# Latent attention's pair step in another order, with the second batch's value product moved into the next step

**Profile.** The page is one execution under the profiler, slowest core; times in us unless marked ns, Lnnn a source line. Parts: engine busy times, 40 slices in busy tenths (PEclk is TensorE's granted clock), DMA queues, the critical chain, the costliest instruction groups (busy, mean ns, idle before and its releaser), DMA issues.

```text
span 1482.6 us, 52033 instructions
## 1 busy us (share of the span) xinstructions
PE 1220.4 (82%) x19272; PEld 814.2 (55%) x19272; DVE 1199.2 (81%) x3130; ACT 997.8 (67%) x1912; POOL 783.1 (53%) x1252
## 2 busy tenths in 40 slices
PE   4877777786688888888888888886899968899887
PEld 2555555554466666666767766765455543333333
DVE  3778787777489999998888888885477869999999
ACT  2777777776578887778888888885444435555555
POOL 3676676762236666665434434435233326666666
PEclk9899999999599999999999999999899979999999
DMA  7100000000000000000000000000000000000000
GB/s 168 54 2 2 2 3 2 3 2 2 1 3 4 3 2 3 3 3 9 17 13 16 16 13 16 16 9 3 0 1 0 0 1 15 16 16 16 16 16 20
DMA packets 25696, 18.80 MB, mean 13 GB/s; under 512 B 3888, under 2 KB 22816, under 8 KB 25504
## 3 DMA queue, kind: packets, MB, share of 16 engines
q1 hardware_dynamic: 25504, 16.00, 4.1%
HBM read 11.80 MB, written 4.19 MB: 11 GB/s over the span
## 4 chain that ended last, share of the span: by engine, by line
DVE 27%; PE 25%; issue 20%; POOL 13%; ACT 12%; DVEq 1%; ACTq 1%; SPq 0%; DMA 0%; POOLq 0%
DVE negm L708 6%; DVE V L1246 5%; PE SS L945 4%; PE B L967 4%; POOL xn L445 3%; PE PB L567 3%; POOL Y L434 3%; DVE QK L764 3%; PE SS L502 2%; DVE V L1216 2%; POOL rstd L450 2%; DVE st6c L774 2%; PE PB L570 1%; PE PB L260 1%; ACT T L635 1%
## 5 line engine op out<-in xcount | busy, mean ns | idle before, releaser
L708 DVE TENSOR_REDUCE negm<-SS 128x8 bf16<-128x1024 f32 (+1 forms) x256 | 304.3, 1189 | 45.2 <-PE SS L502 41.7
L838 POOL TENSOR_TENSOR r<-r,mvc 128x256 f32<-128x256 f32 x64 | 39.2, 612 | 227.5 <-DVE mvc L790 227.5
L510 PE MATMUL SS<-mT,sel 32*128 32x128 bf16 (+1 forms) x2048 | 151.0, 223 | 1.0 <-ACT T L635 0.9
L514 PE MATMUL SS<-QKT 32*128 32x128 f16 (+1 forms) x2048 | 143.8, 216 | 0.0
L1170 PE MATMUL SS<-w_e,P 128*128 128x512 f32 x256 | 121.5, 619 | 16.5 <-DVE V L1246 15.4
L1203 POOL TENSOR_TENSOR P<-P 128x512 f32<-128x512 f32 x64 | 82.2, 1284 | 86.2 <-ACT P L1187 86.2
L502 PE MATMUL SS<-QKT 32*128 32x128 f16 (+1 forms) x2048 | 101.3, 217 | 27.3 <-DVE negm L708 10.4
L514 PEld LDWEIGHTS SS<-QKT 32*128 32x128 f16 (+1 forms) x2048 | 110.1, 112 | 0.0
L510 PEld LDWEIGHTS SS<-mT,sel 32*128 32x128 bf16 (+1 forms) x2048 | 106.3, 111 | 1.9 <-ACT T L635 1.7
L502 PEld LDWEIGHTS SS<-QKT 32*128 32x128 f16 x2048 | 71.7, 93 | 56.1 <-DVE negm L708 43.4
L1170 PEld LDWEIGHTS SS<-w_e,P 128*128 128x128 f32 x256 | 47.5, 195 | 87.2 <-issue 49.9
(11 more groups left out here) (221 smaller groups left out, 3850.1 us busy)
## 6 DMA issues: line engine op xcount, KB each, us to landing
out_dram<-O SPq DMA_DIRECT2D x64, 64.0 KB, 1.5
cx<-in_ctx SPq DMA_DIRECT2D x32, 120.0 KB, 2.2
mask_rows<-in_mask_Bx1xS2x_bk SPq DMA_DIRECT2D x1, 960.0 KB, 12.6
w_f<-in_L_xattn_ffW SPq DMA_DIRECT2D x2, 256.0 KB, 3.4
X<-in_x SPq DMA_DIRECT2D x1, 256.0 KB, 2.9
gb<-in_L_xattn_g SPq DMA_DIRECT2D x3, 64.0 KB, 6.4
gb<-in_L_xattn_b SPq DMA_DIRECT2D x3, 64.0 KB, 6.6
id<-in_c_ident SPq DMA_DIRECT2D x1, 64.0 KB, 2.4
```

The source lines that it names most:

```text
L510: pe.matmul(SS[0:nkt, 2 + j % 2, h, :], sel[r, NG * bt + h, 0:nkt], mT[r, :], start=True, stop=False)
L514: mm = pe.matmul(SS[0:nkt, 2 + j % 2, h, :], QKT[r, p, bt, 1, h, 0:nkt], QKT[r, p, bt, 0, h, :], start=False, stop=True)
L708: v.tensor_reduce(negm[:, 2 * u:2 * u + 2, NG * b:NG * b + NG], SS[:, 0:2, :, 0:nk], AX, ALU.max, negate=True).then_inc(pa["max"].sem, 1)
```

**Old kernel.**

| what | value |
|---|---|
| device time, median of 3 | 1484.82 us |
| profiled execution, its own time | 1484.5 us |
| span of the profiled execution | 1482.6 us |
| one full step of latent attention | 10.36 us (from 198.21 to 208.56 us) |
| full steps at that distance | 28 (from 53.66 to 343.19 us) |
| last addition of latent attention (L415) starts | 366.90 us |
| busy in the step from 198.21 to 208.56 us | PE 8.12, DVE 8.04, ACT 7.89, POOL 7.26 us |

**Reference program.**

```python
c_q = x @ W_DQ
Qc = (c_q @ W_UQ).reshape(B, S, 16, 8); Qr = rope((c_q @ W_QR).reshape(B, S, 16, 4))
c_kv = x @ W_DKV
Kc = (c_kv @ W_UK).reshape(B, S, 16, 8); Kr = rope(x @ W_KR)        # Kr is shared by the heads
V = (c_kv @ W_UV).reshape(B, S, 16, 8)
Q, K = concat([Qc, Qr]), concat([Kc, Kr])
scores = where(causal, clip(Q @ K.T, -80, 80), -inf)
attn = softmax(scores / sqrt(12)) @ V
x = x + attn @ W_O                                                   # x here: layernorm(x) goes in
```

**Modification.** The order of the four engines' streams within a step is altered. On TensorE the `split` transposes move from behind the second scores to ahead of the first value product, and the second batch's value product, `values(1)`, becomes the first thing of the following step (it then works on the pair in `outp`). Its eviction by ScalarE, `take(1)`, goes with it; ScalarE also takes `qB` earlier and the second exponentials, `exps(1)`, last. On VectorE the norm's statistics and their aggregation move ahead, the clips back. On GpSimd one copy trades places with two subtractions. No operation is added or removed.

```diff
@@ TensorE
             def values(b):
-                s = vals
+                s = (vals, outp)[b]
...
+            if outp is not None:
+                values(1)
             if soft is not None:
                 scores(0)
...
+            if split is not None:
+                s = split
+                pe.wait_ge(m["lo"].sem, m["lo"].at(s + 1))
+                pe.wait_ge(m["rlo"].sem, m["rlo"].at(s + 1))
+                for b in range(2):
+                    for t in range(2):
+                        for h in range(NG):
+                            mm = pe.transpose((B0h, B1)[b][:, t, h, :], ...
+                    mm.then_inc(m["qA_ps" if b == 0 else "qB_ps"].sem, 1)
             if vals is not None:
                 values(0)
...
             if soft is not None:
                 scores(1)
-            if split is not None:
-                ... (the block above)
-            if vals is not None:
-                values(1)
@@ ScalarE
             def take(b):
-                s = vals
+                s = (vals, outp)[b]
...
+            if outp is not None:
+                take(1)
             if soft is not None:
                 exps(0)
             if vals is not None:
                 take(0)
+            if split is not None:
+                (qB: wait for qB_ps and ST, copy B1 to mQKT)
             if proj is not None or outp is not None:
                 (XO)
-            if soft is not None:
-                exps(1)
             if split is not None:
-                (qB)
                 (k2)
-            if vals is not None:
-                take(1)
+            if soft is not None:
+                exps(1)
@@ VectorE
             (t1 of split)
-            if vals is not None:
-                clip(vals, 2)
+            if norm is not None:
+                (stats)
             (rden and O of outp)
+            if norm is not None:
+                (aggr)
             (lo of split)
             if vals is not None:
-                clip(vals, 3)
+                clip(vals, 2)
             (qA of split)
-            if norm is not None:
-                (stats)
+            if vals is not None:
+                clip(vals, 3)
             if soft is not None:
                 clip(soft, 0)
-            if norm is not None:
-                (aggr)
-            if soft is not None:
                 clip(soft, 1)
             (X addition of outp)
@@ GpSimd
                 po.wait_ge(m["rhi"].sem, m["rhi"].at(s + 1))
-                po.wait_ge(m["hi"].sem, m["hi"].at(s + 1))
-                po.tensor_copy(mQK[:, :, 2, :, DQK:ROWS_MLA], mQK[:, :, 1, :, 0:DQK])
                 po.tensor_tensor(mQK[:, :, 0, :, d1], qr, mQK[:, :, 0, :, d0], ALU.subtract)
                 po.tensor_tensor(mQK[:, :, 1, :, d1], kr, mQK[:, :, 1, :, d0], ALU.subtract
                                  ).then_inc(m["rlo"].sem, 1)
+                po.wait_ge(m["hi"].sem, m["hi"].at(s + 1))
+                po.tensor_copy(mQK[:, :, 2, :, DQK:ROWS_MLA], mQK[:, :, 1, :, 0:DQK])
```

More of the change, by code:

```diff
@@ L237, in pe_mla @@
                 mm.then_inc(m["OTt"].sem, 1)
+            if split is not None:
[5 more added lines that the diff above has]
+                        for h in range(NG):
+                            mm = pe.transpose((B0h, B1)[b][:, t, h, :],
+                                              mQK[:, b, t, 4 * h:4 * h + 4, :].rearrange("t h r -> t (h r)"), id16[:])
+                    mm.then_inc(m["qA_ps" if b == 0 else "qB_ps"].sem, 1)
             if vals is not None:
@@ L324, in act_mla @@
                 take(0)
+            if split is not None:
+                s = split
+                act.wait_ge(m["qB_ps"].sem, m["qB_ps"].at(s + 1))
+                act.wait_ge(m["ST"].sem, m["ST"].at(2 * s - 2))
+                act.activation(mQKT[:, s % 2, 1, 0:2].rearrange("r t g k -> r (t g k)"),
+                               B1.rearrange("r t g k -> r (t g k)"), ACT.Copy).then_inc(m["qB"].sem, 1)
             if proj is not None or outp is not None:
@@ L365, in dve_mla @@
                 v.tensor_tensor(y2[:, :, :, 1], xp[:, :, :, 0], sinw[:, 1], ALU.mult).then_inc(m["t1"].sem, 1)
-            if vals is not None:
-                clip(vals, 2)
+            if norm is not None:
+                s = norm
+                if s == 2:
+                    v.wait_ge(s_x1, 16 * 3)
+                v.wait_ge(m["aggr"].sem, m["aggr"].at(s))
+                for b in range(2):
+                    ins = v.bn_stats(st6[:, b, :], X[:, 2 * s + b, :])
+                ins.then_inc(m["stats"].sem, 1)
             if outp is not None:
@@ L378, in dve_mla @@
                                 ).then_inc(m["O"].sem, 1)
+            if norm is not None:
+                s = norm
+                v.wait_ge(m["stats"].sem, m["stats"].at(s + 1))
+                v.wait_ge(m["xn"].sem, m["xn"].at(s))
+                for b in range(2):
+                    ins = v.bn_aggr(mv[:, b, :], st6[:, b, :])
+                ins.then_inc(m["aggr"].sem, 1)
             if split is not None:
```

**After the run.** Run time stayed within half a per cent, up by 0.44%.

| | before | after |
|---|---|---|
| device time, median of 7 runs each | 1484.79 us | 1491.1 us |
| ratio, 95% interval | | 1.0044 (1.0032 to 1.0056) |
| span of the profiled execution | 1482.6 us | 1489.3 us |
| a full step of latent attention | 10.36 us | 10.43 us |
| rope products (first VectorE work) of the first full step start | 53.66 us | 50.39 us |

The changed kernel is slower by 0.44%. The last four rows add up to the 6.7 us by which the spans differ: filling the pipeline 3.3 us less, the steps 4.8 more, the tail 4.0 more, the rest of the kernel 1.2 more.

What follows compares the result with a forecast made beforehand. The prediction took a ring of waits across the engines, with no engine full, to bound latent attention's 28 full steps: 10.36 us becoming 10.6, 7 us more, head and tail even, giving 1491 us, between 1476 and 1502.

Steps and rivals of the forecast that it cites:

- The old step is a ring through GpSimd's norm: Latent attention before the change: norm, split, transposes, qA, statistics, clip, then aggregation lets the next norm start; 10.36 us.
- The new ring and its members: Latent attention after the change: split's transposes at 4.3 us, values(0) until 6.4, k2 until 9.2, then projections.
- The ring's length: Full step of latent attention after the change: summed about 10.7 us, reckoned 10.6; 0.24 us more in 28 steps, 7 us.
- The counter-case: Last projection waits for k2 alone: ring 10.2 us, 4 to 5 us back, 1479 us; faster by over 0.2% given 0.30.
- Head and tail "as even": Filling and end of latent attention: no net change claimed, as values(1) and its eviction only change steps.

**Why the prediction was right.**

**The main cause, stated outright.** The change takes GpSimd's norm off the path, and in the same stroke ties a new ring of nearly the same length: rope products (VectorE's first work on the projections), V copies, eviction of the second value product, transposes of its result, reciprocal, O (the division), aggregation of the norm, lo (VectorE's subtraction that gives the second fp16 part), the split's transposes, and from there through the first value product and ScalarE's copies to the next projections. A step takes 10.43 us instead of 10.36. Two of the moves were measured alone. With only the norm's statistics and aggregation early, in the old order, the kernel took 1471.13 us, 13.1 less than the kernel before; with only the second value product and its eviction moved, 1492.84, 8.6 more. The gain of the first is gone in the new order, because there GpSimd no longer ends the wait: its last subtraction was done at 200.48 us and lo at 201.79, and the split's transposes started at 201.84. And the new ring is what holds the step: with lo merely moved ahead of the reciprocal, the changed kernel took 1457.99 us and 9.50 us a step. What the other moves are worth by themselves (the split's transposes and the copy `qB` earlier, the second exponentials last, the clips back, GpSimd's copy later) no run shows.

**The old step is a ring through GpSimd's norm, closed by the aggregation behind the copy `qA`: right.** The early norm alone, in the old order, shortened the step from 10.36 to 9.90 us.

**The new ring and its members: right, nearly to the hundredth in the front.** I put the split's transposes at 4.3 us after the rope products, measured 4.17 (201.84 - 197.67); the end of the first value product at 6.4, measured 6.25; the end of `k2`, ScalarE's last copy of the split, at 9.2, measured 9.03.

**The ring's length: too long.** I summed 10.7 and reckoned 10.6; it was 10.43. The step of the argument that was mis-sized is its end, "output product 0.50, first projection 0.85, last projection 1.06": from the start of the output product (205.83) to the next rope products (208.10) it was 2.27 us and not 2.41, and 0.13 came from ahead of it, since the split's transposes started at 4.17 and not 4.3. So 28 steps by the ring alone cost some 2 us and not 7. The counter-case (the last projection waits for `k2` alone, 10.2 us) did not come: it began 0.44 us after `k2` was done, behind the first projection.

**What filled a part of the gap: the clock.** The forecast had no term for it. Two full steps of the changed kernel, in each of its two traces, ran at a granted clock of 0.85 and took 11.6 to 11.7 us. That is 2.4 us of the 4.8 that the full steps lost. Of the other 2.4 us the ring makes some 2; the rest is single steps (the first full step of the kernel before took 9.89 us).

**Head and tail "as even": right as a sum (+0.8 us), wrong in both parts.** The first full step starts 3.3 us earlier, and 3.0 of that lie in one step of the filling: 7.33 us at a granted clock of 1.00, before 10.30 us at 0.67. With the norm put back late this step took 8.84 us at 0.81, and with only the value product moved 10.24 us at 0.67. So the new order shortens this step without the early norm too, and the moved value product alone does not; how much of it is the order and how much the clock is not separated. The tail is 4.0 us longer: in the last step the second value product, its eviction and all that follows now stand in series, and the last two additions are 4.77 us apart instead of 3.11. Another tail step took 8.14 us where its counterpart took 6.28. It ran at a granted clock of 0.79, but the clock is not what made it longer, since with the norm put back late the same step took 8.14 us at 1.00 (first line: the changed kernel; second: with the norm late):

```profile
353.74:361.88 8.14, 6.07 (x136) 4.48 (x130) 5.65 (x8) 5.23 (x8) 0.00 (x0) 0.79 0.01 2
```

```profile
347.75:355.89 8.14, 5.40 (x159) 3.99 (x149) 5.66 (x8) 6.64 (x10) 0.00 (x0) 1.00 0.01 2
```

The low clock shows one step later: 5.78 us to the next addition, with the norm late 4.26. So some 1.5 us of the tail are the clock's.

So the time came out as forecast (1491 against 1491.1) and the mechanism was the forecast one, but the exact agreement is luck. The full steps were reckoned at 7 us more and measured at 4.8, and of these 2.4 are low clock; head and tail added 0.8, and the rest of the kernel, which the change doesn't touch, 1.2 (in the traces of all variants that rest took from 1113.5 to 1116.9 us). Without the low clock in the full steps and the tail, 3.9 us in all, and with the filling as it was, the change would have cost some 2.8 us by these numbers, an estimate.

**A belief that fell.** I thought that the early norm was worth something in the new order too. With the norm put back late the changed kernel took 1483.17 us, 7.9 less, and 10.29 us a step; 3.9 us are the shorter step, 28 times 0.14, and 2.4 the two steps at the low clock, which its trace doesn't have. The norm's aggregation had been set between O and lo, inside the new ring: moved behind lo alone, with the statistics left early, it gave the same step of 10.29 instead of 10.43 us, and 1484.95 us.

**What to carry to other kernels.**

In a software pipeline over engines that each run in order, find the ring that sets the step, and when a reordering cuts it, sum the ring that the new order ties, from one operation back to itself: the new step is the longest ring, whatever the old one gave up. Two good-looking moves are to be measured apart, since what one gives in the old order can be gone in the new: the early norm gave 13.1 us in the old order and cost time in the new one. In the stretch of an engine's stream that others wait for, work for another stage (here an aggregation of 0.16 us, or a whole division ahead of lo) goes behind the result that is waited for, not ahead of it.

**What the runs showed of the hardware that was not expected.**

TensorE's granted clock fell to half, from 2.4 to 1.2 GHz, for about 3 us in some steps of the changed kernel (0.82 in the microsecond from 275, then 0.50 from 276 to 279, 0.98 from 279). Ahead of it TensorE had waited 1.64 us for lo, as it does in every step; most steps with that same wait kept the full clock, so the wait alone does not decide it. With the norm put back late TensorE waited 1.51 us, and none of the 28 full steps was long; with the aggregation alone behind lo it waited as long, and one was. What singles out a step stayed open. In the tail it is the same: TensorE was busy for 0.24, 0.64 and 0.57 us of the three microseconds from 354, and the clock fell; with the norm put back late it was busy for 0.25, 0.63 and 0.58 us from 348, and the clock stayed at 1.00. The Trainium skill ("TensorE: Matmul & The Clock Gate", section "What's actually happening") has the clock at these two levels by how busy TensorE has been, and the trace agrees with the two levels (1.00 and 0.50).

A small operation on GpSimd became five times as long by its place alone. The variance plus epsilon, 128x2, in the kernel before and after (duration in ns as minimum, median, maximum):

```profile
L448 POOL TENSOR_SCALAR veps<-mv x32: 217/218/228, 14.8 to 332.6; 128x2 f32<-128x2 f32 x32
```

```profile
L449 POOL TENSOR_SCALAR veps<-mv x32: 217/1192/1192, 14.8 to 332.5; 128x2 f32<-128x2 f32 x32
```

In the changed kernel it runs beside VectorE's clips, which read two tensors from SBUF, and the pair of clips of 2.35 us took 2.77. In the long step from 270.67 us the small operation came later, behind the clips: it took 0.22 us there and the pair 2.36. The Trainium skill ("SBUF — State Buffer", section "Who interferes with whom") says that a VectorE instruction with two SBUF inputs contends with a GpSimd instruction that reads SBUF, and the trace agrees. It cost nothing here: with the same long clips (2.79 us) and the aggregation out of the ring the step was 10.29 us.
